# Splitting V into its two parts where it is produced, and storing both, in a fused LoRA attention kernel

## The edit

V is split in the projection stage instead of in the attention. ScalarE copies the finished PSUM bank as fp32r into `v_hi`, VectorE subtracts it from the bank into `v_lo`, and SyncE stores both, to two DRAM tensors. The bank is released, and the store issued, after `v_lo` instead of after the copy. Each buffer waits for both of its stores. In the attention the two parts are loaded straight into the tiles that the value matmuls read; the 16 copies on ScalarE and the 16 subtractions on GpSimd are gone, and TensorE waits for the two loads.

```diff
-    v_all = nc.dram_tensor("v_all", (KVH, T, B, D), F32, kind="Internal").ap()
+    v_hi_d = nc.dram_tensor("v_hi_d", (KVH, T, B, D), F32, kind="Internal").ap()
+    v_lo_d = nc.dram_tensor("v_lo_d", (KVH, T, B, D), F32, kind="Internal").ap()
...
-        v_raw = sb(late, "v_raw", [P, B, D])
+        v_hi3 = sb(late, "v_hi3", [P, B, D], F32R)
+        v_lo3 = sb(late, "v_lo3", [P, B, D], F32R)
...
-            dma.dma_start(v_raw[:, half, :], v_all[one, :, half, :].rearrange("a p b d -> p (a b) d")).then_inc(v_in[h], 16)
+            dma.dma_start(v_hi3[:, half, :].bitcast(F32), v_hi_d[one, :, half, :].rearrange("a p b d -> p (a b) d")).then_inc(v_in[h], 16)
+            dma.dma_start(v_lo3[:, half, :].bitcast(F32), v_lo_d[one, :, half, :].rearrange("a p b d -> p (a b) d")).then_inc(v_in[h], 16)
...
-            v_rows = [sb(c, f"v_rows{i}", [P, GW]) for i in range(2)]
+            v_hi = [sb(c, f"v_hi{i}", [P, GW], F32R) for i in range(2)]
+            v_lo = [sb(c, f"v_lo{i}", [P, GW], F32R) for i in range(2)]
...
-                            sp.wait_ge(v_done, n + 1)
+                            sp.wait_ge(v_lo_done, n + 1)
...
-                            sp.dma_start(v_all[g, :, b, :].rearrange("g t d -> t g d"),
-                                         v_rows[i][:, :].rearrange("t (g d) -> t g d", d=D)).then_inc(v_out[i], 16)
+                            for src, dst in ((v_hi, v_hi_d), (v_lo, v_lo_d)):
+                                sp.dma_start(dst[g, :, b, :].rearrange("g t d -> t g d"),
+                                             src[i][:, :].bitcast(F32).rearrange("t (g d) -> t g d", d=D)).then_inc(v_out[i], 16)
...
                             if n >= 2:
-                                act.wait_ge(v_out[n % 2], 16 * (n // 2))
-                            act.activation(v_rows[n % 2][:, :], ps_p[n % 4][:, :], ACT.Copy).then_inc(v_done, 1)
+                                act.wait_ge(v_out[n % 2], 32 * (n // 2))
+                            act.activation(v_hi[n % 2][:, :], ps_p[n % 4][:, :], ACT.Copy).then_inc(v_hi_done, 1)
...
-                        if n >= VU:
+                        if n < VU:
+                            dve.wait_ge(v_hi_done, n + 1)
+                            dve.tensor_tensor(v_lo[n % 2][:, :], ps_p[n % 4][:, :], v_hi[n % 2][:, :].bitcast(F32),
+                                              ALU.subtract).then_inc(v_lo_done, 1)
+                        else:
...
                         if 4 <= n < VU + 4:
-                            pe.wait_ge(v_done, n - 3)
+                            pe.wait_ge(v_lo_done, n - 3)
...
-            v_hi = sb(c, "v_hi", [P, B, D], F32R)
-            v_lo = sb(c, "v_lo", [P, B, D], F32R)
+            v_hi, v_lo = v_hi3, v_lo3
...
-                        sp.wait_ge(v_lo_done, 2 * g + 2)
...
-                        act.activation(v_hi[:, rows, :], v_raw[:, rows, :], ACT.Copy).then_inc(v_hi_done, 1)
...
-                        pool.tensor_tensor(v_lo[:, rows, :], v_raw[:, rows, :], v_hi[:, rows, :].bitcast(F32), ALU.subtract).then_inc(v_lo_done, 1)
...
                     def values(t, g, b):
-                        pe.wait_ge(v_lo_done, 2 * g + b // HALF + 1)
+                        pe.wait_ge(v_in[b // HALF], 32 * (g + 1))
```

More of the change, by code:

```diff
@@ L545, in program @@
             first_packs = sem(c, "first_packs")
-            v_done = sem(c, "v_done")
+            v_hi_done = sem(c, "v_hi_done")
+            v_lo_done = sem(c, "v_lo_done")
             scaled = sem(c, "scaled")
@@ L590, in _ @@
                             for i in range(2):
-                                sp.wait_ge(v_out[i], 16 * VU // 2)
+                                sp.wait_ge(v_out[i], 16 * VU)
                                 sp.wait_ge(k_out[i], 16)
@@ L736, in program @@
             wq_lo_done = sem(c, "wq_lo_done")
-            v_hi_done = sem(c, "v_hi_done")
-            v_lo_done = sem(c, "v_lo_done")
             wo_hi_done = sem(c, "wo_hi_done")
@@ L877, in slots @@
                                 pt(t - 1, None if not first else t - 1)
[L878 to L881, removed]
                             if b < HALF and not last:
@@ L901, in slots @@
                                 ao_hi_part(g)
-                    v_hi_part(0, 0)
                     over_heads(act, slots)
@@ L915, in wq_lo_part @@
                                            ALU.subtract).then_inc(wq_lo_done, 1)
-                    def v_lo_part(g, half):
-                        pool.wait_ge(v_hi_done, 2 * g + half + 1)
-                        rows = slice(half * HALF, (half + 1) * HALF)
-                        pool.tensor_tensor(v_lo[:, rows, :], v_raw[:, rows, :], v_hi[:, rows, :].bitcast(F32), ALU.subtract).then_inc(v_lo_done, 1)
                     def rotate(n, half, h):
@@ L939, in slots @@
                                 wq_lo_part(G * g + b + 1, b)
[L940 to L943, removed]
                             if b == 1:
@@ L952, in slots @@
                                                    ALU.subtract).then_inc(ao_lo_done, 1)
-                    v_lo_part(0, 0)
                     over_heads(pool, slots)
```

## The computation

```python
q = lora_linear(x, wq, aq, bq, adapter_indices).reshape(B, Tt, H, D)
k = lora_linear(x, wk, ak, bk, adapter_indices).reshape(B, Tt, HKV, D)
v = lora_linear(x, wv, av, bv, adapter_indices).reshape(B, Tt, HKV, D)
q, k = apply_rope(q, positions, D, THETA), apply_rope(k, positions, D, THETA)
qg = q.reshape(B, Tt, HKV, G, D)                       # G = 4
logits = jnp.einsum('bqhgd,bkhd->bhgqk', qg, k) / np.sqrt(D)
p = jax.nn.softmax(jnp.where(mask, logits, lowest), axis=-1)
o = jnp.einsum('bhgqk,bkhd->bqhgd', p, v).reshape(B, Tt, H * D)
return lora_linear(o, wo, ao, bo, adapter_indices)
```

## Where the time went without the edit

| | |
|---|---|
| Median of 3 runs | 822.87 us (820.53 to 827.69) |
| The profiled execution, its own time | 820.53 us |
| Its span, first to last instruction | 818.9 us |
| TensorE matmul busy | 766.7 us, 94% of the span |
| VectorE, ScalarE, GpSimd busy | 531.6, 333.5, 304.5 us |
| Mean granted TensorE clock | 0.977 |
| DRAM read, written | 67.21 MB, 16.53 MB |

### One profiled run, no edit

One profiled execution on the slowest core, in us unless ns is written; L12 is line 12 of the kernel. 1 busy time (PEld: TensorE's weight loads), 2 busy tenths in 40 slices (PEclk: granted clock), 3 DMA queues, 4 the chain that ended last, 5 costly groups with the idle time before them and its releaser, 6 DMA issues. The chain is left out here.

```text
span 818.9 us, 13664 instructions
## 1 busy us (share of the span) xinstructions
PE 766.7 (94%) x4280; PEld 641.4 (78%) x4280; DVE 531.6 (65%) x1412; ACT 333.5 (41%) x940; POOL 304.5 (37%) x277
## 2 busy tenths in 40 slices
PE   4588899989789999999999999999999999988898
PEld 3477788877678888888888888888888888875686
DVE  2689532688576676767676667767676766754883
ACT  3264433211263454355345345336344533442540
POOL 5300030244374364346337336435533722520320
PEclk9899799999899999999999999999999999999899
DMA  9992276665224026015112304401501201600402
GB/s 267 333 289 64 65 199 186 163 212 186 58 62 107 1 56 164 1 51 127 40 49 66 102 0 108 110 0 51 147 19 51 64 26 29 133 9 19 115 25 79
DMA packets 101997, 78.47 MB, mean 96 GB/s; under 512 B 60023, under 2 KB 70423, under 8 KB 101703
## 3 DMA queue, kind: packets, MB, share of 16 engines
q1 hardware_dynamic: 100018, 71.44, 33.0%
q0 software_dynamic: 1792, 6.49, 2.4%
q10 hardware_dynamic: 148, 0.07, 0.0%
HBM read 67.21 MB, written 16.53 MB: 102 GB/s over the span
## 5 line engine op out<-in xcount | busy, mean ns | idle before, releaser
L934 POOL TENSOR_TENSOR prob<-prob,rinv 128x512 f32<-128x512 f32 x64 | 66.7, 1042 | 192.0 <-DVE rinv L1025 192.0
L873 ACT ACTIVATE prob<-sm,nmax 128x128 f32<-128x128 f32 x256 | 100.1, 394 | 77.2 <-DVE nmax L1010 77.2
L927 POOL TENSOR_TENSOR qt<-qc,qs 128x512 f32<-128x512 f32 x60 | 77.9, 1298 | 94.4 <-DVE qs L968 94.4
L1098 PE MATMUL ps_out<-wo_hi,ot_hi 128*128 128x512 f32 x256 | 106.5, 416 | 4.3 <-DVE ot_lo L987 2.4
L862 ACT ACTIVATE ot_hi<-ps_o 128x512 fp32r<-128x512 f32 x64 | 38.1, 595 | 155.5 <-PE ps_o L1086 155.5
L1099 PE MATMUL ps_out<-wo_lo,ot_hi 128*128 128x512 f32 x256 | 100.7, 393 | 0.0
L1100 PE MATMUL ps_out<-wo_hi,ot_lo 128*128 128x512 f32 x256 | 100.6, 393 | 0.0
L80 PE MATMUL ps_q<-x1t_hi,blk_hi 128*128 128x512 f32 x240 | 100.4, 418 | 0.0
L81 PE MATMUL ps_q<-x1t_lo,blk_hi 128*128 128x512 f32 x240 | 95.4, 397 | 0.0
L82 PE MATMUL ps_q<-x1t_hi,blk_lo 128*128 128x512 f32 x240 | 95.2, 397 | 0.0
L968 DVE TENSOR_TENSOR qs<-ps_q,sin_t 64x512 f32<-64x512 f32 x120 | 82.7, 689 | 3.7
(11 more groups left out here) (202 smaller groups left out, 1770.2 us busy)
## 6 DMA issues: line engine op xcount, KB each, us to landing
wo_raw<-in_L_cond_wo SPq DMA_DIRECT2D x8, 1024.0 KB, 5.8
raw_w<-in_L_cond_wq SPq DMA_DIRECT2D x8, 1024.0 KB, 6.5
w_raw<-in_L_cond_weight SPq DMA_DIRECT2D x7, 1024.0 KB, 7.0
raw_b<-bq_sel SPq DMA_DIRECT2D x56, 128.0 KB, 4.1
raw_b<-bkv_sel SPq DMA_DIRECT2D x16, 256.0 KB, 6.1
v_all<-v_rows SPq DMA_DIRECT2D x16, 256.0 KB, 2.5
k_rot<-kr SPq DMA_DIRECT2D x16, 256.0 KB, 2.7
kt<-k_rot SPq DMA_DIRECT2D x16, 256.0 KB, 2.7
```

The costliest lines, as they stand in the source:

```text
L873: e = act.activation(prob[i][:, h, :], sm[:, h, :], ACT.Exp, bias=nmax[i][:, h:h + 1], scale=-1.0, accum_out=rsum[i][:, h:h + 1])
L927: pool.tensor_tensor(qt[:, half, h, :], qc[:, :], qs[:, :], ALU.add).then_inc(q_done, 1)
L934: pool.tensor_tensor(prob[i][:, :, :], prob[i][:, :, :], rinv[i][:, :].unsqueeze(2).broadcast_to([P, G, T]), ALU.mult).then_inc(prob_done, 1)
L1098: pe.matmul(ps_out[:, :], ot_hi[:, q], wo_hi[:, h, :], start=(h == 0), stop=False)
```

## Forecast, written ahead of the run

TensorE was taken to bound the kernel in both changed stages. From 822.9 us, 1 us gained in the attention and 4 us lost in the V part gave 825.9 us; the prediction was 825.5 us, range 819 to 834 us.

## Timing with the edit

New time over old: 1.0094, so slower.

| | before | changed |
|---|---|---|
| Median | 823.96 us (6 runs, 820.53 to 827.69) | 832.91 us (6 runs, 831.70 to 834.94) |
| Ratio to before | | 1.0094 (95% interval 1.0066 to 1.0121) |
| Span of the profiled execution | 818.9 us | 830.9 us |
| ScalarE, GpSimd busy | 333.5, 304.5 us | 324.5, 283.2 us |
| VectorE busy | 531.6 us | 541.9 us |

The change makes the kernel slower by 0.94%, 7.7 us of 823.96. The ratio rests on more runs than the six of each kernel in the first row: 23 of the changed kernel are on record, 827.33 to 834.94 us, with a median of 831.95. The two medians of six alone differ by 9.0 us, 1.09%.

The account below looks back on a forecast made before the run.

Parts of the forecast that it names:

- within 1%: Whole kernel: the changed time lies within 1% of the time before, chance 0.76.
- What the attention loses is off that path: Attention: 10.0 us of ScalarE copies and 20.6 us of GpSimd subtractions do not bound TensorE, which gains 1 us.
- The prediction's other side: Whole kernel: about 819.5 us if the two stores overlap, landing under 4.7 us, and earlier V closes most small TensorE gaps.
- The loads of V double, and land in the shadow: Attention: doubled loads of V, at a DMA share of 0.25, stay hidden and add no time.
- Both stores have about 4.7 us: V part: of 6.1 us until a buffer is written again, copy and subtraction take 1.3, leaving the stores about 4.7.
- Near full: V part: two sets of stores at a DMA share of 0.66 bring it near full, 20 us more transfers in 50.
- 2 us at each: V part: ScalarE's store waits delay splitting the next weights, costing TensorE 2 us at each of two block ends, 4 in all.

## Afterwards

### Why the prediction was right in its direction and range, and too small in its size

The prediction was 825.5 us, 819 to 834, with "within 1%" as the likeliest class. Measured: 832.91 us, 0.94% slower. The direction, the range and the class held, the class by little: the interval, 0.66 to 1.21%, reaches over 1%. The net loss was forecast as 3 us and is 7.7 us.

**The main cause.** Each unit of V is now stored twice, and ScalarE may write a buffer again only when both stores have landed, with two buffers in turn. Its waits for stores went from 5.2 to 26.6 us. ScalarE also splits the weights of the next block, so TensorE stood for 5.8 us at the end of the first V block. Three numbers show it: a second store added alone to the kernel before makes it 0.64% slower (0.36 to 0.92%); leaving out the second store in the changed kernel, so that the values are computed from the high part alone, brings 0.94% down to 0.26% (0.08 to 0.45%); and four buffers instead of two, with all stores kept, bring it down to 0.21% (0.00 to 0.41%), with the V part at 45.6 us, against 45.5 before and 52.8 with the change. The V part is 7.3 us longer by this, and 2.5 us more are lost between it and the attention, from the same stores and from the doubled loads of the first head (below).

**"What the attention loses is off that path": right.** The 64 slots take 517.8 us before and after, though ScalarE lost 16 copies of 0.62 us and GpSimd 16 subtractions of 1.3 us there. The prediction took 1 us of gain and got none that the trace shows. Work taken from engines that wait for TensorE was worth nothing here. The prediction's other side, 819.5 us, takes off 2.4 us, which is all of TensorE's idle time in that stretch, and 1 us more, for which no row gives a source.

**"The loads of V double, and land in the shadow": right in the attention, wrong for the first head.** These first loads run in the K part, which works through two blocks of weights. The second K block, from its first matmul to the first of the queries, takes 25.6 us before, and 25.9 us when V is only stored twice; it takes 27.2 us with the change, with four buffers, and when the low part is loaded but not stored. So the doubled loads cost about 1.6 us there, a term that the prediction put at nothing. By what chain they reach VectorE, for whose weights TensorE waits at the end of that block, is not shown.

**"Both stores have about 4.7 us": right as an account, and it named the tight place.** The loop of one buffer is copy, subtraction, the issue of the first store, and the landing of the second, which is counted from the start of its issue. With the medians of the changed kernel that is 0.60 + 0.69 + 0.37 + 4.0 = 5.7 us, and the buffer is wanted again after 6.1 us. The median just fits. The longest landing, 8.8 us, does not, and it comes when a 1 MB load of weights is under way. Nor is it the only one: six of the 16 stores of the low part took 5.6 to 8.8 us, and each of them is the first or second behind a load of weights. "Near full" was nearly so: the busy share of the DMA engines over the V part rose from 0.68 to 0.82. The Trainium skill, "DMA: Bandwidth & Descriptors", section "Anatomy of one DMA — SWDGE (gpsimd) path", gives for a DMA issued from GpSimd about 2.0 us and the bytes at 436 GB/s, by which 256 KB would take an estimated 2.6 us. The stores here are issued from SyncE, and the trace of before has nearly the same, 2.5 us, as their median. With a second store beside it the medians here are 3.5 us for the first of a pair and 4.0 us for the second.

**"2 us at each" of two ends of blocks, 4 us in all: the term that was mis-sized.** The first end cost 5.8 us, the second 0.7 us, so the waits alone were 6.5 us. The first end is the expensive one in the other runs too: with the high part's store issued ahead of the subtraction the two waits were 4.1 and 0.6 us, and with a second store alone in the kernel before 2.8 and 0.3 us. The prediction averaged over the stage (4 MB more at 200 GB/s) where most of the size comes from one collision: a 1 MB load, issued at 117.96 us, meets the stores of two units and stops ScalarE for 7.06 us, just ahead of the end of a block. That this load is what stretched the store to 8.8 us is read from the order in the trace; no run moved the load.

**Left out: the clock.** After the wait of 5.8 us the matmuls started 0.43 us apart for 2.7 us instead of 0.23 us, with a mean granted clock of 0.60 over 131.5 to 135 us, so that part of it was at 1.2 GHz. This cost 1.3 us more. The Trainium skill, "TensorE: Matmul & The Clock Gate", section "What's actually happening", says that the gate falls to 1.2 GHz after idling; the trace agrees here. A second such stretch, 1.5 us, came behind a wait of 2.08 us at the end of the first K block, but it made nothing longer: the block that it lies in takes 27.2 us with it, and 27.2 us in the kernel with four buffers, which has none there and waits longer at the end.

**Left out: the K part behind V.** From the last matmul of V to the first of the second K block it is 27.8 us instead of 26.8. This first K block takes 27.8 to 28.0 us in every kernel that stores V twice (34.1 with the weights split earlier), and 26.6 us when the low part is not stored. ScalarE waits 9.5 us there for the LoRA weights of the second K block, which are issued behind the last stores of V, instead of 6.7 us before; a second store alone makes it 9.6 us. So about 1 us comes from the doubled stores and about 1.6 us in the next block from the doubled loads, each read from one profiled execution per kernel. Deeper buffers do not take this away, and it is larger than the 1.7 us (0.0 to 3.4) that four buffers leave over the kernel before.

**What is still open.** The share of VectorE's subtraction beside doubled stores: storing the high part without waiting for it gave 0.84% (0.60 to 1.08), which cannot be told from 0.94%. With one store the V part with the subtraction in it is 0.3 us longer than before.

### What to carry to other kernels

When a store is added to a loop over a few buffers, write down the time of one turn (copy, second operation, issues, landing) against the time until the buffer is wanted again, and use the longest landing, beside the largest load of the stage, and not the median. If they are close, ask what else the engine that waits for the buffer has to do: here it prepares the weights, and its wait reached TensorE. Deeper buffers, laid in a tile that is idle in this stage, took most of the loss away; splitting the weights one unit earlier gave 1.13% (0.66 to 1.59) and only moved the place where it was paid, to a wait of 8.1 us in the K part. And when a change doubles the traffic of the later stage, look for its first transfers, which may run under the stage before: here they cost about 1.6 us that the later stage itself did not show.

### What the runs showed of the hardware that was not expected

- A store of 256 KB that lands in 2.5 us (median) alone lands in 3.5 and 4.0 us as the first and second of a pair. The issue on SyncE, 0.37 us for the first and 0.55 us for the second as a rule, took up to 2.28 us behind the 1 MB load of the first V block, and 0.51 to 0.58 us behind that of the second. The Trainium skill, "DMA: Bandwidth & Descriptors", section "Issuing engines are not separate DMA queues", says that DMAs initiated by the scalar, sync or gpsimd engine run on the same 16 DMA engines and interleave; that the stores slow down beside the load agrees with it.
- With four buffers the DMA engines were busy for 0.97 of the V part, and TensorE lost nothing there: 45.6 us, against 45.5 us at 0.68.
- TensorE came back at half clock, at once or within four steps, from idle times of 4.1, 5.8 and 8.1 us in the V and K parts. Behind the ten of 1.9 to 3.1 us in the seven traces it did so four times (2.08, 2.64, 2.66, 2.82 us) and six times not (1.88, 2.06, 2.33, 2.65, 3.04, 3.10 us), so there the length of the wait alone does not tell what comes.
